# Attention probabilities transposed by a DMA instead of by TensorE and copies out of PSUM

### What is the reference?

```python
q = _fq_sym(q, axis=-1)
k = _fq_sym(k, axis=-1)
v = _fq_sym(v, axis=2)
attn = jnp.einsum('bhqd,bhkd->bhqk', q, k)
attn = jax.nn.softmax(attn.astype(jnp.float32), axis=-1)
attn = _fq_unsigned(attn, axis=-1)          # 0..255 steps of the row's largest
out = jnp.einsum('bhqk,bhkd->bhqd', attn, v)
out = jnp.transpose(out, (0, 2, 1, 3)).reshape(B, N, C)
return out @ Wp + bp
```

### What does the change do?

One DMA transpose for each unit, issued by SyncE, reads the unit's bytes in `prob` as 1,024 two-byte elements per row and writes them turned, eight blocks of 128 by 128, straight into `words`. TensorE's transposes, the two PSUM banks and both engines' copies are gone. A two-byte element carries two keys, so the order of keys in `v_int` is changed to match. The widening lags five units behind, not four, the product eight, not seven, and the output ten, not nine. The exponential waits for the transpose that read its buffer four units before. SyncE's program is a plain sequence of 256 transposes, with the loads of queries in between; a transpose waits for its exponential and for the widening that frees its buffer.

```diff
             def values_turned():
-                        w, j = (NB * n + i) // 4, (NB * n + i) % 4
+                        w, j = (NB * n + i) // 2, (NB * n + i) % 2
                         for c in range(KC):
-                            src = vq[:, c, 512 * w:512 * w + 512].rearrange("p (q j) -> p j q", j=4)[:, j, :]
+                            src = vq[:, c, 256 * w:256 * w + 256].rearrange("p (q j) -> p j q", j=2)[:, j, :]
...
-        NS, NP, NB, NW, NV = 4, 4, 2, keep["words"].shape[1], 2
-
-        WORDS_LAG, VECTOR_WORDS_LAG, TURN_LAG, WIDEN_LAG, PV_LAG, OUT_LAG = 2, 5, 4, 4, 7, 9
-        SA, SB, WORD_BANK, O_BANK = 0, 2, 4, 6
+        NS, NP, NW, NV = 4, 4, keep["words"].shape[1], 2
+
+        WIDEN_LAG, PV_LAG, OUT_LAG = 5, 8, 10
+        SA, SB, O_BANK = 0, 2, 6
...
+        turned = [sem(f"turned{n}") for n in range(NW)]
...
-        def copy_words(eng, copy, at, done):
-            eng.wait_ge(turned, at.unit() + 1)
-            if at.at_least(NW):
-                eng.wait_ge(widened, at.unit() - NW + 1)
-            copy(words[:, at.k % NW, :], bank(WORD_BANK + at.k % NB).bitcast(U32)).then_inc(done, 1)
+        def wait_turned(eng, at):
+
+            eng.wait_ge(turned[at.k % NW], 16 * (BODY // NW * at.i + at.k // NW + 1))
...
         @block.sync
         def _(sp):
+            def turn(at):
+                sp.wait_ge(exp_made, at.unit() + 1)
+                if at.at_least(NW):
+                    sp.wait_ge(widened, at.unit() - NW + 1)
+                sp.dma_start_transpose(words[:, at.k % NW, :].bitcast(U16).rearrange("p (w q) -> p w q", q=P),
+                                       prob[:, at.k % NP, :].bitcast(U16)).then_inc(turned[at.k % NW], 16)
+
...
-            with sp.Fori(1, T // 2) as i:
-                for slot in range(2):
-
-                    used = NH * (2 * i + slot - 1)
-                    sp.wait_ge(sb_mm, used)
-                    sp.wait_ge(bias_made, used)
-                    sp.wait_ge(exp_made, used)
-                    load_queries(sp, keep, qT, 2 * i + slot, slot)
+            for unit in range(UNITS):
+                at = At(unit // BODY, unit % BODY, True)
+                turn(at)
+                if at.head() == 0 and 0 < at.tile() < T - 1:
+                    load_queries(sp, keep, qT, at.tile() + 1, (at.tile() + 1) % 2)
...
         @block.tensor
-                v = at.before(TURN_LAG)
-                if v.exists():
-                    pe.wait_ge(exp_made, v.unit() + 1)
-                    if v.at_least(NB):
-                        wait_words_out(pe, v.before(NB))
-                    for n in range(4):
-                        last = pe.transpose(bank(WORD_BANK + v.k % NB)[:, n * P:n * P + P],
-                                            prob[:, v.k % NP, 512 * n:512 * n + 512].bitcast(F32), keep["ident"][:, :])
-                    last.then_inc(turned, 1)
...
         @block.vector
-                v = at.before(VECTOR_WORDS_LAG)
-                if v.exists() and by_vector(v.k):
-                    copy_words(dve, dve.tensor_copy, v, words_out_d)
...
         @block.scalar
                     if at.at_least(NP):
-                        act.wait_ge(turned, at.unit() - NP + 1)
+                        wait_turned(act, at.before(NP))
...
-                v = at.before(WORDS_LAG)
-                if v.exists() and not by_vector(v.k):
-                    copy_words(act, act.copy, v, words_out_a)
...
         @block.gpsimd
                 v = at.before(WIDEN_LAG)
                 if v.exists():
-                    wait_words_out(pool, v)
+                    wait_turned(pool, v)
...
-                    pool.tensor_scalar(pT[:, v.k % NV, :, :].rearrange("p (w j) q -> p w j q", j=4),
-                                       words[:, v.k % NW, :].bitcast(U8).rearrange("p (w q j) -> p w j q", w=4, j=4),
+                    pool.tensor_scalar(pT[:, v.k % NV, :, :].rearrange("p (w j) q -> p w j q", j=2),
+                                       words[:, v.k % NW, :].bitcast(U8).rearrange("p (w q j) -> p w j q", w=8, j=2),
```

More of the change, by code:

```diff
@@ L30 @@
 U32 = mybir.dt.uint32
+U16 = mybir.dt.uint16
 ALU = mybir.AluOpType
@@ L1556, in attention_and_experts @@
             sem, ("sa_mm", "sb_mm", "max_a", "max_b", "bias_made", "exp_made"))
-        turned, words_out_a, words_out_d, widened, pv_mm = map(
-            sem, ("turned", "words_out_a", "words_out_d", "widened", "pv_mm"))
+        widened, pv_mm = map(sem, ("widened", "pv_mm"))
+        turned = [sem(f"turned{n}") for n in range(NW)]
         rz_made, o_made = sem("rz_made"), sem("o_made")
@@ L1755, in step @@
                                    accum_out=z[:, at.slot(), at.head():at.head() + 1]).then_inc(exp_made, 1)
-                v = at.before(WORDS_LAG)
-                if v.exists() and not by_vector(v.k):
-                    copy_words(act, act.copy, v, words_out_a)
-            steps(act, WORDS_LAG, step)
+            steps(act, 0, step)
             experts.scalar(act)
```

### Where does the old version spend its time?

One profiled execution on the slowest core, in us unless ns is written; L12 is line 12 of the kernel. 1 busy time (PEld: TensorE's weight loads), 2 busy tenths in 40 slices (PEclk: granted clock), 3 DMA queues, 4 the chain that ended last, 5 costly groups with the idle time before them and its releaser, 6 DMA issues.

```text
span 1097.7 us, 24992 instructions
## 1 busy us (share of the span) xinstructions
PE 888.7 (81%) x8565; PEld 623.7 (57%) x8565; DVE 952.6 (87%) x1782; ACT 796.7 (73%) x1006; POOL 660.5 (60%) x653
## 2 busy tenths in 40 slices
PE   6999999999865777777777777776777776778898
PEld 5878787878643344444444444444444444445797
DVE  4779888988965999999998999997999998999343
ACT  2363445344432999999998999997999998999221
POOL 4323222322211688888887888886888887888300
PEclk9999999999976999999999999998999998998899
DMA  8000000000002100000000000000000000600000
GB/s 268 11 10 2 10 11 10 0 10 1 1 0 81 66 12 10 3 11 12 0 10 5 9 11 11 0 10 2 12 11 1 10 10 2 89 1 1 1 38 39
DMA packets 32866, 22.00 MB, mean 20 GB/s; under 512 B 20230, under 2 KB 30748, under 8 KB 32796
## 3 DMA queue, kind: packets, MB, share of 16 engines
q1 hardware_dynamic: 32592, 20.98, 7.1%
q10 hardware_dynamic: 204, 0.02, 0.0%
HBM read 12.34 MB, written 2.10 MB: 13 GB/s over the span
## 4 chain that ended last, share of the span: by engine, by line
DVE 30%; issue 21%; PE 8%; ACT 5%; POOL 2%; DVEq 1%; POOLq 0%; ACTq 0%
DVE s_score L1711 15%; DVE s_score L1703 11%; ACT s_prob L1753 4%; DVE v1T L1606 2%; PE ps L1645 2%; PE ps L1373 2%; POOL s_pT L1783 2%; PE ps L1332 1%; PE ps L1667 1%; ACT v1T L1606 1%; PE ps L1383 1%; PE ps L1677 1%; PE ps L1357 0%; DVE qT L1459 0%; DVE qT L1473 0%
## 5 line engine op out<-in xcount | busy, mean ns | idle before, releaser
L1753 ACT ACTIVATE s_prob<-s_score,s_bias,sq_tile 128x2048 uint8<-128x2048 f32 x256 | 536.6, 2098 | 20.1 <-POOL s_bias L1774 19.8
L1783 POOL TENSOR_SCALAR s_pT<-v1T 128x2048 bf16<-128x2048 uint8 x256 | 486.8, 1902 | 35.1 <-DVE v1T L1606 17.4
L1645 PE MATMUL ps<-kT,v1T 128*128 128x512 bf16 x1024 | 314.6, 391 | 155.0 <-DVE s_score L1711 113.9
L1703 DVE TENSOR_SCALAR_CACHE_REDUCE s_score<-ps 128x1024 f32<-128x1024 f32 x256 | 312.4, 1220 | 23.5 <-PE ps L1645 23.5
L1711 DVE TENSOR_SCALAR_CACHE_REDUCE s_score<-ps,s_smax 128x1024 f32<-128x1024 f32 x256 | 328.0, 1281 | 0.7 <-PE ps L1645 0.7
L1645 PEld LDWEIGHTS ps<-kT,v1T 128*128 128x128 bf16 x1024 | 61.5, 98 | 290.9 <-DVE s_score L1711 246.9
L1667 PEld LDWEIGHTS ps<-ident,s_prob 128*128 128x128 f32 x1024 | 127.5, 144 | 65.7 <-DVE v1T L1606 20.6
L1667 PE MATMUL ps<-ident,s_prob 128*128 128x128 f32 x1024 | 159.7, 279 | 0.4
L1677 PEld LDWEIGHTS ps<-w,s_pT 128*128 128x128 bf16 x4096 | 140.7, 96 | 5.8 <-POOL s_pT L1783 2.5
L1677 PE MATMUL ps<-w,s_pT 128*128 128x16 bf16 x4096 | 140.8, 170 | 2.0 <-POOL s_pT L1783 2.0
L1606 ACT COPY v1T<-ps 128x512 uint32<-128x512 uint32 x208 | 119.0, 572 | 10.8 <-PE ps L1667 10.8
(11 more groups left out here) (181 smaller groups left out, 1202.4 us busy)
## 6 DMA issues: line engine op xcount, KB each, us to landing
v1T<-qT SPq DMA_DIRECT2D x32, 128.0 KB, 2.7
ctx<-in_ctx SPq DMA_DIRECT2D x8, 256.0 KB, 2.8
qT<-in_L_ffn_w SPq DMA_DIRECT2D x2, 1024.0 KB, 6.8
gu<-in_L_ffn_gate_up_proj SPq DMA_DIRECT2D x4, 512.0 KB, 5.9
qT<-x_all SPq DMA_DIRECT2D x16, 128.0 KB, 5.4
out<-qT SPq DMA_DIRECT2D x4, 512.0 KB, 2.6
x_all<-in_x SPq DMA_DIRECT2D x1, 1792.0 KB, 12.3
dn<-in_L_ffn_down_proj SPq DMA_DIRECT2D x4, 256.0 KB, 6.8
```

Of the source, the lines that this page charges most:

```text
L1645: last = pe.matmul(bank((SA, SB)[half] + n), q_tile[:, at.slot(), at.head() // 2, at.head() % 2, :], keep["kT"][:, at.head() // 2, c:c + 5 ...
L1703: dve.tensor_scalar(score[:, n, 0:HALF], both(SA), 1.0, None, ALU.mult, ALU.max, accum_out=smax[:, n, 0:1]).then_inc(max_a, 1)
L1753: act.activation(prob[:, at.k % NP, :], score[:, n, :], ACT.Exp, bias=bias[:, n:n + 1], scale=sq_tile[:, at.slot(), 0, at.head():at.head() ...
L1783: pool.tensor_scalar(pT[:, v.k % NV, :, :].rearrange("p (w j) q -> p w j q", j=4), words[:, v.k % NW, :].bitcast(U8).rearrange("p (w q j) ...
```

### How fast was the old version?

| | |
|---|---|
| median of 3 runs | 1102.85 us (1099.79 to 1103.03) |
| span of the profiled execution | 1097.7 us |
| PE (TensorE matmul) busy | 888.7 us, 81% |
| DVE (VectorE) busy | 952.6 us, 87% |
| ACT (ScalarE) busy | 796.7 us, 73% |
| POOL (GpSimd) busy | 660.5 us, 60% |
| first and last score matmul (L1645) start | 350.6 us, 1012.0 us |
| granted TensorE clock, 600 to 800 us | 0.97 |
| busy in 600 to 800 us | PE 153.5, DVE 193.2, ACT 191.4, POOL 167.2 us |

### Did it help?

The edit saved 3.4% of the run time.

| | before | changed |
|---|---|---|
| device time, median | 1101.32 us (4 runs, 1097.63 to 1103.03) | 1062.9 us (4 runs, 1060.2 to 1064.01) |
| ratio, 95% interval | 1 | 0.9656 (0.9633 to 0.9679) |
| span of the profiled execution | 1097.7 us | 1061.2 us |
| first score matmul's weight load to the last one's | 350.6 to 1012.0, 661.4 us | 352.4 to 970.3, 617.9 us |
| from there to the end of the span | 85.7 us | 90.9 us |

The stretch of scores became 43.5 us shorter and what follows it 5.2 us longer; it began 1.8 us later. 43.5 - 5.2 - 1.8 = 36.5 us is the difference of the spans. The start of the first score differed between 350.6 and 356.9 us over the traces of this study, also where the attention alone was edited, so the 1.8 us are not put down to the change.

A forecast was written before the change was run, and what follows sets the result against it. The prediction took VectorE to bound the attention stage, with ScalarE next. From 1103 us it took 31 for copies and 7 for waits and added 3 at the end: 1068 us, range 1050 to 1350, if the transposes keep up.

The forecast's parts named there:

- VectorE sets the pace: Attention stage: VectorE's two passes over a unit's scores set the pace, 2.35 us in the steady stretch, 2.56 us on average.
- ScalarE as next in line: Attention stage: ScalarE's exponential and copies take about 2.55 us a unit, falling to about 2.1 us with the change.
- The term of 31 us for VectorE's copies: Attention stage: removing VectorE's word copies gives back 0.12 us a unit over 256 units, 31 us.
- The term of 7 us for VectorE's wait for scores: Attention stage: VectorE's wait for TensorE, 0.08 us a unit, up to 20 us, counted at a third, 7 us.
- the DMA would keep up: SyncE's transposes: 256 KB every 2.35 us, 1.7 us of issue a unit, landing within about 7 us, would fit narrowly.
- The rival, a transpose at the rate of 128 KB copies one after another: DMA transposes slower than copies: 5.4 us a unit, kernel 1830 us; a large chance, 0.44 for any slower result.
- The end: End of the kernel: one step more of lag and a transfer's delay cost about 3 us.
- The smaller rival, TensorE's clock: TensorE's clock falls once it has less to do; no size or separate chance given.

### Why the kernel became faster, and where the prediction was right or wrong

The main cause: the copies of turned words out of PSUM left VectorE and ScalarE, and the DMA engines that took over the turning kept up without being waited for. With VectorE's 48 copies alone put back into the changed kernel the stretch of scores grew by 31.1 us, with ScalarE's alone by 13.1 us. The change shortened that stretch, first score to last, from 661.4 to 617.9 us, and the kernel from 1101.3 to 1062.9 us (ratio 0.9656, 0.9633 to 0.9679). By runs that put back one part at a time, one trace of each, the 43.5 us divide so:

- 28.0 us are VectorE's 48 copies (641.9 us with them and TensorE's transposes put back, against 613.9 us with the transposes alone).
- TensorE's transposes gave -4.0 us: the changed kernel with them put back has the shorter stretch, 613.9 against 617.9 us.
- 19.5 us lie between the kernel before and the run with TensorE's transposes and VectorE's copies put back (661.4 against 641.9 us). Of these, 18.3 us are waits of VectorE for scores, most of them three stalls of 4.50 us in TensorE, taken up below; why they are gone was not tried. That leaves 1.2 us for ScalarE's 208 copies, the longer lags and the DMA as the source of the words, which were not taken apart.

So, the stalls apart, ScalarE's copies cost at most 1.2 us as long as VectorE's were there. With VectorE's gone they hold the pace: that is the 13.1 us by which they lengthened the changed kernel's stretch, and without moving them too part of VectorE's 28.0 us would not have come.

Point by point:

**That VectorE sets the pace was right but half the story.** It does so after the change: busy 199.19 of 200 us in the middle, a unit every 2.35 us between tile ends, 2.41 on average. Before, ScalarE stood close behind it: with its copies in four units of five it needs 2.47 us a unit, and the kernel before took 2.51 (units 128 to 192, 166.9 us less 6.1 us of waits for scores). With all copies given to ScalarE and none left on VectorE the old kernel took 1098.24 us, ratio 0.9982 (0.9960 to 1.0003), with ScalarE at 2.56 us a unit and no idle time in 600 to 800 us. The prediction counted ScalarE as next in line, at about 2.55 us with its four copies in five, 0.08 us more than it needs, because it took the copy at its record's length. Taking the copies off one engine alone, with the other paying for them, would have been worth nothing measurable.

**The term of 31 us for VectorE's copies was right.** It was 0.12 us for each of 256 units; the runs give 28.0 and 31.1 us. A copy of 687 ns holds up the next pass by 0.60 us, and 48 x 0.60 = 29.

**The term of 7 us for VectorE's wait for scores was mis-sized and read as a wait of every unit.** The prediction took 6.4 us in 78 units as 0.08 us a unit, 20 us in all, and counted a third of it, without a reason for the third, as an effect of taking TensorE's transposes away. The wait fell from 23.5 us to 5.2 us; these 5.2 are two waits at the first scores, which both kernels have. Of the 18.3 us that went, 13.5 are three stalls of 4.50 us, one at the start of every second pass of the loop over 32 units (units 96, 160 and 224). One of them made up most of the 6.4 us. The first, from the timeline of the kernel before:

```profile
592.04 0.08 DVE L1711 DVE_READ_ACCUMULATOR s_score<-ps,s_smax 128x1 f32 x1
...
592.34 0.56 ACT L1606 COPY v1T<-ps 128x512 uint32<-128x512 uint32 x1
...
595.43 0.13 PEld L1645 LDWEIGHTS ps<-kT,v1T 128*128 128x128 bf16 x2 [4.27 <-issue]
...
596.62 1.22 DVE L1703 TENSOR_SCALAR_CACHE_REDUCE s_score<-ps 128x1024 f32<-128x1024 f32 x1 [4.50 <-PE ps L1645]
...
598.22 0.59 ACT L1606 COPY v1T<-ps 128x512 uint32<-128x512 uint32 x1 [3.23 <-PE ps L1667]
```

TensorE stood idle for 4.27 us ahead of score matmuls, waiting for nothing that the profile shows, and not for a word copy: the last one had ended at 592.90, and ScalarE itself then waited for TensorE. What does come with a stall is traffic on the DMA queue that the profile calls instruction. Pages of the kernel before, of the one with all copies on ScalarE, and of the changed kernel:

```profile
q8 instruction: 52, 0.85, 0.4%
```

```profile
q8 instruction: 34, 0.56, 0.2%
```

```profile
q8 instruction: 23, 0.38, 0.2%
```

The traces have three stalls, one and none, and each stall comes with nine packets of 16 KB, the first two of them at the stall itself. With TensorE's transposes put back into the changed kernel there are 25 packets and no stall, with VectorE's copies too, so neither the amount of TensorE's work nor VectorE's copies bring the stalls by themselves. What does, in the two kernels whose words go through PSUM and in none of the six with DMA transposes, stays open. That the untraced executions of the kernel before have the stalls too is not shown; its 25 times lie between 1096.1 and 1105.7 us, and one without any of the three would be an estimated 13.5 us shorter, near 1085. The other 4.8 us that went are seven waits of 0.3 to 1.0 us, all in short stretches with the granted clock at 0.50 to 0.72, three of them right behind the stalls.

**That the DMA would keep up was right, with more room than feared.** The prediction allowed 1.7 us of issue and about 7 us to landing. Its 1.7 us came from one slow pair of plain copies, 0.86 us each; by their median, 0.61 us, it would have been 1.23. A transpose of 256 KB took 1.23 us to issue and landed in 3.0 us; one exponential waited for one, 0.3 us, between 450 and 950 us. The rival, a transpose at the rate of 128 KB copies one after another and a kernel of 1830 us, did not happen. The Trainium skill (Advanced Engine Details and Errata, X-Bar Transpose (TRN2)) says that transposing DMAs are as fast as regular ones; in landing the trace agrees, 3.0 us for 256 KB beside 2.9 us for an ordinary 128 KB. In engine time it does not quite: the queue's share went from 7.1% of 1097.7 us to 42.2% of 1061.2 us, 370 us for 67.1 MB, an estimate of 181 GB/s while busy, where the queue's traffic before (20.98 MB in 78 us, a mix of other transfers) went at 269.

**The end was dearer than forecast.** 3 us were allowed for one more step of lag and a transfer's delay; the part behind the last score grew by 5.2 us. VectorE there waited 9.3 us for residual rows, whose loads SyncE issued only behind the last transpose. With these loads moved up the part shrank by 2.5 us only, as TensorE came next, and the time did not change beyond its interval (0.9662, 0.9633 to 0.9691, against 0.9656).

**The smaller rival, TensorE's clock, happened and cost little.** With its transposes gone the granted clock in the middle went from 0.97 to 0.90, between the levels of 1.2 and 2.4 GHz on average and near the upper one, and a score matmul from 389 to 429 ns. With TensorE's transposes put back, their output unread, it was 1.00 and 380 ns. VectorE then starts each pass at once, where in the changed kernel some start 0.07 us late. First the changed kernel, then the one with transposes put back, timelines:

```profile
843.56 0.08 DVE L1685 DVE_READ_ACCUMULATOR s_score<-ps 128x1 f32 x1
843.63 1.28 DVE L1693 TENSOR_SCALAR_CACHE_REDUCE s_score<-ps,s_smax 128x1024 f32<-128x1024 f32 x1
```

```profile
842.29 0.08 DVE L1693 DVE_READ_ACCUMULATOR s_score<-ps 128x1 f32 x1
842.29 1.28 DVE L1701 TENSOR_SCALAR_CACHE_REDUCE s_score<-ps,s_smax 128x1024 f32<-128x1024 f32 x1
```

Between 365 and 960 us 49 of the changed kernel's 494 passes start so late, 3.3 us together, and one of 497 with the transposes back. With VectorE's copies put back and no transposes (clock 0.82) there are 89, 6.2 us, which accounts for nearly all by which that run's 31.1 us exceed the 28.0. The stretches differ by 4.0 us, from one trace each; the ratios, 0.9628 and 0.9656, have overlapping intervals, so the whole kernel's times do not show this cost.

That 1068 us were forecast and 1062.9 measured is in part luck. The waits that vanished were worth 11 us more than counted, for a cause the prediction did not have, while VectorE's copies gave 3 us less and the clock, the end and a first score 1.8 us later took back 8.

### What carries over to other kernels?

When two engines share a chore and both are within a few per cent of the pace, moving the chore from one to the other buys nothing (0.9982 here); giving it to a third party that is idle, here the DMA engines, frees both. Before trusting such a move, compare the transfer's issue time with the pace (1.23 against 2.41 us) and its landing time with what the buffers allow (3.0 against about 7 us, three units), and look at what now stands behind the new transfers in the issuing engine's order. Before a wait is divided by the number of units, look at its single pieces: 6.4 us in 78 units was one stall of 4.50 us and three short waits, and in the whole stage three such stalls made up 13.5 of 18.3 us. And a wait for TensorE is not a sign that its work is the cost: with the transposes put back the wait did not return.

### What did the hardware show that was not expected?

- Less work made TensorE slower: granted clock 0.90 without the transposes, 1.00 with them, 429 against 380 ns for the same score matmul.
- In the kernel before, TensorE stood still for 4.3 us at three of the loop's turns, with packets on the DMA queue named instruction at the same time; other kernels with as much work for TensorE had no such stall.
- A DMA transpose of 256 KB from SBUF to SBUF landed in 3.0 us and took SyncE's queue 1.23 us, a plain copy of 128 KB 2.9 us and 0.62 us (medians of the changed kernel): twice the bytes took twice the issue time and hardly longer to land.
- A ScalarE copy of 128x512 words, 0.57 us by its record in the kernel before, lengthened the unit by 0.47 us, and a VectorE copy of 0.69 us by 0.60 us: the records of neighbours overlap at their edges.
